# Redrawn order lists, a redrawn table of weight splits, and semaphore waits put in another order, in a two-layer perceiver on 8 cores

### What does this kernel compute?

```python
x = x + _L0_xattn_ref(_layernorm(x, axis=-1), ctx_4096, L0_xattn_Wq, ...)
x = x + _L0_attn_ref(_layernorm(x, axis=-1), L0_attn_Wq, L0_attn_bq, ...)
x = x + _L0_ffn_ref(_layernorm(x, axis=-1), L0_ffn_gate_w, ...)
x = x + _L1_xattn_ref(_layernorm(x, axis=-1), ctx_4096, L1_xattn_Wq, ...)
x = x + _L1_attn_ref(_layernorm(x, axis=-1), L1_attn_Wq, ...)
x = x + _L1_ffn_ref(_layernorm(x, axis=-1), L1_ffn_W, L1_ffn_b)

# the cross-attention, both layers
hidden = concatenate([context, latents], axis=1)
q, k, v = latents @ Wq, hidden @ Wk, hidden @ Wv      # split into heads
attn = softmax(einsum(q, k) * scale)
out = einsum(attn, v) @ Wo
```

### What does the change do?

The lists and the table of splits are drawn anew. In every step with several waits, the order of the waits is changed; some waits are dropped where another wait or an earlier step covers them: the arrival of a chunk is awaited only by an engine's first piece of it, and on TensorE the waits for operands and for the free bank are merged into one, since both count the same semaphore. `proj_free` counts evictions in order.

```diff
-STEPS0 = "n+2 t+1 te+1 s+3 ph+2 sm+3 pl+2 q o q ev ev pe+1 p+1 sx+3"
-STEPS1 = "t+1 n+2 s+3 ev sm+3 te+1 pl+2 ph+2 sx+3 o q p+1 ev q pe+1"
+STEPS0 = "o te+1 ph+2 n+2 t+1 s+3 sm+3 pl+2 q q ev ev pe+1 p+1 sx+3"
+STEPS1 = "t+1 n+2 s+3 te+1 ev sm+3 pl+2 ph+2 sx+3 o q p+1 q ev pe+1"
 
 
 
 SPLITS = """
-wo0_1=dddd wq0_1=aaaa wq0_2=aaaa wo0_0=aaaa wo0_3=dddd wo0_2=aadd wq0_3=dddd a0_wq=dddd wk1=aadd a0_wk=dddd a0_wv=dAdA wv1=dddd a0_wo=dddd up0=dddd
-fe=dddd up1=dddd fc2=dddd down0=dddd down1=dddd wq1_00=ddda wq1_10=aada wq1_01=dddD wq1_20=dddd wo1_00=dddd wq1_11=dddd wq1_21=dddd wo1_01=dddd
-wq1_30=ddad wo1_10=dddd wq1_31=dddd wo1_11=dddd wo1_20=dddd wo1_21=dddd wo1_30=dddd wo1_31=dddd a1_wkv=dddd a1_wq=dddd a1_wo=adad
+wo0_1=dddd wq0_1=aaaa wq0_2=aaaa wo0_0=adad wo0_3=ddda wo0_2=aaad wq0_3=dadA a0_wq=dddd wk1=aadd a0_wk=dddA a0_wv=dAdA wv1=aada a0_wo=addd up0=ddad
+fe=dddd up1=dddd fc2=dddd down0=dddd down1=dddd wq1_00=ddda wq1_10=aada wq1_01=dddD wq1_20=dddd wo1_00=dddd wq1_11=addd wq1_21=dddd wo1_01=dddD
+wq1_30=dddd wo1_10=dddd wq1_31=ddad wo1_11=Aaaa wo1_20=dddd wo1_21=dddd wo1_30=addd wo1_31=dddd a1_wkv=dadd a1_wq=dddd a1_wo=adad
 """
 START = """
-wk0/0.act.pool warm0/12 stat/0 stat/1 xn/0 xn/1 wk0/1.act.pool wk0/2.act.dve xt/0 wk0/3.act.pool ev xt/1 ctx/0.act.dve ev ctx/2.act.dve warm0/2
-ctx/1.act.dve ctx/3.act.pool kc/0 wq0_0/0.act.pool wq0_0/1.act.pool kl/0 ev wq0_0/2.act.dve wq0_0/3.act.pool ev wv0/0.act.pool q/0 q/2 ev q/1
-wv0/1.act.dve ev ev wv0/2.act.pool wv0/3.act.dve
+wk0/0.act.pool stat/0 warm0/12 stat/1 wk0/2.act.dve xn/0 xn/1 wk0/1.act.pool xt/0 wk0/3.act.pool xt/1 ctx/0.act.dve warm0/2 ev ctx/2.act.dve
+ctx/1.act.dve ctx/3.act.pool wq0_0/0.act.pool ev kc/0 wq0_0/1.act.pool ev kl/0 wq0_0/2.act.dve wq0_0/3.act.pool wv0/1.act.dve ev q/2 wv0/0.act.pool ev
+q/1 wv0/2.act.pool ev q/0 wv0/3.act.dve ev
 """
 FIRST = """
-o/2.0.01 | o/2.1.01 o/2.2.01 | o/3.0.0 o/3.1.0 | o/2.3.01 o/3.2.0 | o/3.3.0 add1/0 busy/3 stat1/0 o/3.0.1 o/3.1.1 o/3.2.1 o/3.3.1 xn1/0 add1/1 stat1/1
-xt1/0 ev xn1/1 sq/0 sk/0 ev ev xt1/1 ev as/0 sq/1 am/0 ax/0 ev am/1 ax/1 sk/1 as/2 an/0 am/2 an/1 ev at/0 ax/2 sv/0 am/3 ev an/2 as/4 ax/3 an/3 am/4
-sv/1 at/1 at/2 ev ax/4 am/5 as/6 vc/0 an/4 at/3 ev ax/5 am/6 an/5 ax/6 am/7 ap/0 at/4 an/6 ev at/5 ax/7 an/7 ap/1 ev at/6 ao/0 ev at/7 vc/1 stat2/0
-xn2/0 ap/2 ev ev ap/3 ev xt2/0 ev ao/1 ev up0/0 ev f/0 ev up1/0 stat2/1 ev e/0 ev xn2/1 h0/0 h1/0 g/0 ev xt2/1 ev fc2/0 routed/0 up0/1 ev f/1 ev h0/1
-up1/1 ev e/1 ev down/0 g/1 h1/1 ev y/0 routed/1 yx/0 down/1 stat3/0 fc2/1 xn3/0 xt3/0 ev kc/0 vl/0 y/1 yx/1 stat3/1 ev ev vc/2 xn3/1 ev ev xt3/1 ev
-kl/0 kl/1 ev
+o/2.0.01 | o/2.1.01 o/2.2.01 | o/3.0.0 o/3.1.0 | o/2.3.01 o/3.2.0 | o/3.3.0 add1/0 stat1/0 o/3.3.1 o/3.0.1 o/3.1.1 add1/1 o/3.2.1 xn1/0 stat1/1 xt1/0
+sq/0 ev xn1/1 sk/0 ev ev xt1/1 as/0 ev sq/1 am/0 as/2 ax/0 ev am/1 ax/1 sk/1 an/0 am/2 am/3 an/1 ev at/0 ax/2 sv/0 ev an/2 as/4 at/1 ax/3 an/3 am/4
+sv/1 at/2 ax/4 am/5 as/6 ev an/4 vc/0 at/3 ev ax/5 ax/6 am/6 an/5 am/7 ap/0 at/4 an/6 ev at/5 ax/7 ap/1 an/7 ev at/6 ao/0 ev at/7 vc/1 stat2/0 xn2/0
+ap/2 ev ev ap/3 ev xt2/0 ev ao/1 ev up0/0 ev f/0 ev up1/0 stat2/1 ev e/0 ev xn2/1 h0/0 h1/0 g/0 ev xt2/1 ev fc2/0 f/1 routed/0 up0/1 ev ev h0/1 up1/1
+ev e/1 down/0 g/1 h1/1 ev y/0 ev routed/1 yx/0 down/1 stat3/0 fc2/1 xn3/0 xt3/0 ev kc/0 vl/0 y/1 yx/1 ev stat3/1 ev vc/2 xn3/1 ev xt3/1 ev kl/0 kl/1
+ev ev
 """
 SECOND = """
-o/2.0.01 | o/2.1.01 o/2.2.01 | o/2.3.0 o/2.4.0 o/2.7.0 | o/3.0.0 o/2.6.0 o/3.1.0 o/2.5.0 o/3.2.0 | o/3.3.0 o/3.4.0 o/3.5.0 o/3.6.0 o/3.7.0 add4/0 |
-stat4/0 o/2.3.1 o/2.4.1 | o/2.5.1 o/2.6.1 o/2.7.1 xn4/0 | xt4/0 | o/3.0.1 o/3.1.1 o/3.2.1 o/3.3.1 ev wmag o/3.5.1 wsum o/3.6.1 o/3.4.1 o/3.7.1 ev
-wscale wclamp wtern add4/1 busy/1 stat4/1 xn4/1 sk/0 sq/0 ev ev rk/0 xt4/1 ev rq/0 ev sk/1 ev mk/0 sq/1 mq/0 as/0 am/0 ev ev ax/0 warm/2 am/1 rk/1
-ax/1 rq/1 ev an/0 ev as/2 mk/1 am/2 mq/1 an/1 busy/3 ax/2 am/3 sv/0 an/2 at/0 as/4 am/4 an/3 ev busy/2 ax/3 at/1 sv/1 ev at/2 ax/4 as/6 am/5 at/3 ax/5
-am/6 an/4 ax/6 ev an/5 am/7 ap/0 ap/1 at/4 an/6 ax/7 at/5 an/7 ev ev at/6 at/7 ao/0 ev stat5/0 ap/2 ap/3 ev ev warm/1 ao/1 warm/0 z/0 zs/0 quant/0
-qt/0 ev y1/0 stat5/1 ev z/1 warm/2 ev zs/1 gelu/0 warm/1 qt/1 quant/1 ev y1/1 ev gelu/1 warm/0
+o/2.0.01 | o/2.1.01 o/2.2.01 | o/2.4.0 o/2.7.0 | o/2.3.0 o/3.0.0 o/2.6.0 o/2.6.1 o/2.5.0 o/3.1.0 o/3.2.0 | o/3.3.0 o/3.5.0 o/3.4.0 o/3.6.0 o/3.7.0
+add4/0 | stat4/0 o/2.3.1 o/2.4.1 | o/2.5.1 o/2.7.1 ev xn4/0 | xt4/0 | o/3.0.1 o/3.1.1 o/3.2.1 o/3.3.1 wmag o/3.5.1 wsum busy/2 o/3.6.1 o/3.4.1 o/3.7.1
+ev ev wscale wclamp add4/1 wtern busy/2 stat4/1 xn4/1 sk/0 ev sq/0 ev busy/1 rk/0 xt4/1 rq/0 ev sq/1 ev sk/1 mk/0 mq/0 as/0 am/0 ev ev ax/0 warm/2
+am/1 rk/1 ax/1 ev an/0 rq/1 ev as/2 mk/1 am/2 mq/1 an/1 busy/3 ax/2 am/3 sv/0 at/0 as/4 am/4 an/2 busy/2 ax/3 an/3 ev at/1 sv/1 ev at/2 ax/4 as/6 am/5
+at/3 ax/5 am/6 an/4 ax/6 ev an/5 am/7 an/6 ap/0 ap/1 at/4 at/5 an/7 ax/7 ev ev at/6 warm/1 at/7 ao/0 busy/2 ev stat5/0 ap/2 ap/3 ev ev ao/1 warm/0 z/0
+zs/0 quant/0 qt/0 ev stat5/1 ev warm/2 y1/0 z/1 busy/1 ev zs/1 gelu/0 warm/1 qt/1 quant/1 ev y1/1 ev gelu/1 warm/0
 """
...
 
+    met = set()
     count = {"act": 0, "dve": 0, "pool": 0, "dve lo": 0}
     for j in jobs:
         if j.kind == "split":
             count[j.hi_by] += 1
             j.hi_n = count[j.hi_by]
+            j.hi_first = (j.c, j.hi_by) not in met
+            met.add((j.c, j.hi_by))
             by = "pool" if j.lo_by == "pool" else "dve lo"
             count[by] += 1
...
                 k = j.kind
                 if k == "split" and j.hi_by == "act":
-                    act.wait_ge(*part_arrived(j))
-                    if j.c.freed is not None:
+                    if j.hi_first and j.c.freed is not None:
                         act.wait_ge(*pe_done(j.c.freed))
+                    if j.hi_first or j.c.name in PIECEWISE:
+                        act.wait_ge(*part_arrived(j))
                     act.activation(split(j.c, HI, j.cols), staged(j.c, j.cols), ACT.Copy).then_inc(sm["hi_act"], 1)
...
                 elif k == "sx":
-                    act.wait_ge(sm["nmax"], j.U + 1)
                     if j.U >= 2:
                         act.wait_ge(sm["p_ok"], j.U - 1)
+                    act.wait_ge(sm["nmax"], j.U + 1)
                     for i in range(2):
                         ins = act.activation(probs[:, j.U % 2, i, :], score[j.U % 2][:, i * KEYS:(i + 1) * KEYS], ACT.Exp,
                                              bias=negmax[j.U % 2][:, i:i + 1], accum_out=rowsum[j.U % 2][:, i:i + 1])
                     ins.then_inc(sm["exp_ok"], 1)
                 elif k == "ph":
+                    if j.U >= 2:
+
+                        act.wait_ge(sm["t_full"], j.U - 1)
                     act.wait_ge(sm["rinv_ok"], j.U + 1)
-                    if j.U >= 2:
-
-                        act.wait_ge(sm["t_full"], j.U - 1)
                     for i in range(2):
                         ins = act.activation(split_probs(j, i), probs[:, j.U % 2, i, :], ACT.Copy, scale=rinv[j.U % 2][:, i:i + 1])
                     ins.then_inc(sm["p_hi"], 1)
                 elif k == "te":
-                    act.wait_ge(sm["t_full"], j.U + 1)
                     if j.U >= 2:
                         act.wait_ge(sm["pv_full"], j.U - 1)
+                    act.wait_ge(sm["t_full"], j.U + 1)
                     act.activation(pT[:, j.U % 2].rearrange("p n k -> p (n k)"), turned16, ACT.Copy).then_inc(sm["t_free"], 1)
...
                 elif k == "sm":
+                    if j.U >= 2:
+
+                        dve.wait_ge(sm["exp_ok"], j.U - 1)
                     dve.wait_ge(sm["s_full"], j.U + 1)
-                    if j.U >= 2:
-
-                        dve.wait_ge(sm["exp_ok"], j.U - 1)
                     dve.tensor_reduce(negmax[j.U % 2], score[j.U % 2][:, 0:2 * KEYS].rearrange("p (i k) -> p i k", i=2), AX.X, ALU.max,
...
+            def operands(j):
+
+                k = j.kind
+                if k in ("kl", "q"):
+                    return ready[j.c.stage, "x", 1]
+                if k == "vl":
+                    return ready[j.c.stage, "x", j.t]
+                if k in ("sq", "sk", "sv"):
+                    return ready[1 if j.a == 0 else 4, "x", j.t]
+                if k == "ap":
+                    return ready[1 if j.a == 0 else 4, "v", j.b // 2]
+                if k == "ao":
+                    return ready[1 if j.a == 0 else 4, "att", j.t]
+                if k in ("u", "f"):
+                    return ready[2, "x", j.t]
+                if k == "e":
+                    return ready["f", j.t]
+                return qt_of[j.t] if k == "y1" else 0
+
...
                 k = j.kind
-                if j.F is not None and j.F >= NT + 2:
+                if j.busy and k != "at":
 
                     pe.wait_ge(sm["proj_free"], j.F - 1)
-                if j.F is not None:
                     keep_busy(bank(j), j.busy)
                 for name in j.first:
```

(49 more changed lines are left out.)

### Where does the old version spend its time?

The page is one execution under the profiler, slowest core; times in us unless marked ns, Lnnn a source line. Parts: engine busy times, 40 slices in busy tenths (PEclk is TensorE's granted clock), DMA queues, the critical chain, the costliest instruction groups (busy, mean ns, idle before and its releaser), DMA issues.

```text
span 509.5 us, 11580 instructions; the slowest of 8 cores (501.3 to 509.5 us)
## 1 busy us (share of the span) xinstructions
PE 402.2 (79%) x3661; PEld 267.2 (52%) x3661; DVE 320.6 (63%) x713; ACT 289.6 (57%) x902; POOL 194.3 (38%) x189
## 2 busy tenths in 40 slices
PE   3868597987868845788868998799999998775675
PEld 1344456655467423376427676577676554554431
DVE  4564559468744685456556576668688647568554
ACT  2538968557235765222242488776677764469712
POOL 3343644064652232336334443246457334300021
PEclk8689979879978775799989999989999999897597
DMA  7632942223430121322022422224223401000001
GB/s 210 179 122 40 243 157 84 84 84 93 173 129 2 43 84 28 114 94 100 0 84 91 158 84 84 84 84 151 98 91 120 167 15 71 1 3 2 1 3 41
DMA packets 7995, 44.51 MB, mean 87 GB/s; under 512 B 1024, under 2 KB 1152, under 8 KB 3840
## 3 DMA queue, kind: packets, MB, share of 16 engines
q1 hardware_dynamic: 7936, 43.77, 26.4%
HBM read 43.24 MB, written 0.52 MB: 86 GB/s over the span
## 4 chain that ended last, share of the span: by engine, by line
PE 43%; ACT 19%; DVE 18%; issue 15%; POOL 2%; DMA 1%; DVEq 1%; ACTq 0%; SPq 0%; POOLq 0%
PE banks L1281 35%; ACT area L1013 5%; ACT halves L953 3%; PE banks L1370 2%; DVE halves L1117 2%; ACT area L937 2%; DVE ring L1068 2%; DVE area L1102 2%; DMA stage<-w_wk 1%; ACT ring L933 1%; PE banks L1381 1%; PE banks L1459 1%; ACT area L944 1%; POOL small L906 1%; DVE small L1081 1%
## 5 line engine op out<-in xcount | busy, mean ns | idle before, releaser
L902 POOL TENSOR_TENSOR ring<-stage,ring 128x512 bf16<-128x512 f32 (+4 forms) x149 | 164.5, 1115 | 227.2 <-DVE ring L1068 195.9
L1281 PE MATMUL banks<-xT,ring 128*128 128x256 bf16 (+1 forms) x1116 | 105.7, 254 | 13.1 <-DVE xT L1102 3.5
L1281 PEld LDWEIGHTS banks<-xT,ring 128*128 128x128 bf16 x1116 | 90.3, 102 | 27.6 <-issue 18.7
L1281 PE MATMUL banks<-ring,area 128*128 128x512 bf16 (+1 forms) x348 | 91.5, 414 | 4.4 <-DVE area L1102 3.4
L937 ACT ACTIVATE area<-banks 128x256 bf16<-128x256 f32 (+5 forms) x100 | 42.4, 426 | 40.1 <-PE banks L1281 31.9
L1068 DVE CAST ring<-stage 128x512 bf16<-128x512 f32 (+4 forms) x121 | 63.5, 540 | 0.1
L1117 DVE SCALAR_TENSOR_TENSOR halves<-area,small,halves 128x192 bf16<-128x192 f32 x96 | 44.0, 498 | 24.7 <-ACT halves L953 24.3
L1281 PEld LDWEIGHTS banks<-ring,area 128*128 128x128 bf16 (+1 forms) x348 | 35.6, 105 | 45.4 <-issue 17.6
L1102 DVE TENSOR_TENSOR area<-banks,area 128x256 bf16<-128x256 f32 (+3 forms) x76 | 32.9, 435 | 21.8 <-ACT k1T L937 12.6
L953 ACT ACTIVATE halves<-area,small 128x192 bf16<-128x192 f32 x96 | 38.2, 447 | 13.0 <-DVE small L1113 13.0
L959 ACT ACTIVATE area<-banks 128x768 bf16<-128x768 bf16 x48 | 38.9, 809 | 9.8 <-PE banks L1370 8.9
(11 more groups left out here) (164 smaller groups left out, 619.2 us busy)
## 6 DMA issues: line engine op xcount, KB each, us to landing
stage<-w_wq SPq DMA_DIRECT2D x8, 1024.0 KB, 4.9
stage<-w_wo SPq DMA_DIRECT2D x8, 1024.0 KB, 4.9
stage<-w_wq SPq DMA_DIRECT2D x4, 768.0 KB, 4.9
stage<-w_wo SPq DMA_DIRECT2D x4, 768.0 KB, 7.4
stage<-w_a_wq SPq DMA_DIRECT2D x2, 1024.0 KB, 5.8
stage<-w_a_wo SPq DMA_DIRECT2D x2, 1024.0 KB, 4.7
stage<-w_up SPq DMA_DIRECT2D x2, 1024.0 KB, 5.0
stage<-w_down SPq DMA_DIRECT2D x2, 1024.0 KB, 5.4
```

Of the source, the lines that this page charges most:

```text
L902: pool.tensor_tensor(split(j.c, LO, j.cols), staged(j.c, j.cols), split(j.c, HI, j.cols), ALU.subtract).then_inc(sm["lo_pool"], 1)
L1281: mm = pe.matmul(ps, stat(s), mov(m), start=first and n == 0, stop=last and n == 2, skip_group_check=True)
```

### How fast was the old version?

| | before |
|---|---|
| time, median of 3 runs | 510.76 us (510.72 to 511.41) |
| the profiled execution's own time | 511.04 us |
| span of its slowest core (core 0) | 509.5 us |
| spans of the 8 cores | 501.3 to 509.5 us |
| mean granted TensorE clock of core 0 | 0.889 |
| TensorE busy | 402.2 us (79%) |
| VectorE busy | 320.6 us (63%) |
| ScalarE busy | 289.6 us (57%) |
| GpSimd busy | 194.3 us (38%) |
| chain that ended last, by engine | PE 43%, ACT 19%, DVE 18%, issue 15%, POOL 2% |

### What was predicted before the run?

It took matmuls to bound 270 to 430 us and engine-to-engine hop chains the rest. Some 3 us from reordered waits plus 1 us from lists took 510.76 to 506.8 us, between 500 and 513 us 8 times in 10.

### Faster or slower?

Change in run time: -4.9%.

The kernel went from 510.85 us to 485.77 us (medians of 4 runs each). The ratio is 0.9507, with a 95% interval from 0.9491 to 0.9524: 25.1 us less, where 4 us had been forecast.

A forecast was written before the change was run, and what follows sets the result against it.

The forecast's parts named there:

- matmuls set the pace of the units of layer 1: From 270 to 430 us TensorE is busy 146.10 of 160.00 us; a better order wins at most 13.9 us idle.
- the other stretches: Outside 270 to 430 us, chains hopping between engines set the end, so the delay of each hop counts.
- a hop: Before the turn of the probabilities the gap is 0.24 against 0.14 us, so one blocked hop loses about 0.10 us.
- 57 blocked hops: Three commonest reordered steps, blocked 19, 20 and 18 times: 5.7 us if all on the path, about half gives some 3 us.
- the dropped waits: Waits dropped on TensorE and piece waits dropped from the splits stand mostly where nothing is blocked; given nothing.
- the lists move work without removing any: Redrawn lists and moved splits remove no work; filling TensorE's small gaps before value and key products may give 1 us.
- the strongest way to the other side: More ScalarE splits delay a dozen hops by about 0.5 us each, ending near 514 us; slower overall had chance 0.24.

### Why the prediction missed

The main cause is the redrawn order of the steps. With the new lists and the new table of splits but the old waits, the kernel took 490.23 us, 20.5 of the 25.1 us won; with the new waits alone it took 504.27 us, 6.4 us won. The prediction had the direction right, but put 3 of its 4 us on the waits, the part that brought the smaller share.

- It said that matmuls set the pace of the units of layer 1, so that an order can win back at most their idle time. It held: they went from 131.6 to 128.3 us on the slowest cores, 3.3 of the 24.9 us. But it looked for the gain of the waits in the other stretches, and with the waits alone this stretch gave 2.9 us (131.6 to 128.7 us, mean of the 8 cores) of the 6.0 us by which the mean span fell, the most of all.
- It said that a hop, work handed from one engine to the next, loses 0.10 us where the wait that is met last stands first. It held: from VectorE's end to the turn of the probabilities (their transposition on TensorE) the median was 0.25 us with the old waits and 0.15 us with the new ones, whichever lists the kernel had.
- It priced the waits at 57 blocked hops of which half lie on the path, some 3 us, and the dropped waits at nothing. That is too small for the time: the waits alone won 6.4 us, and 4.5 us when put on top of the new lists. As idle time of TensorE (mean of the 8 cores) they won 1.2 us alone and 3.9 us on top of the new lists; the rest of the gain that they made alone, 4.8 us, was busy time at a higher granted clock, and why it rose is not shown. Reordered and dropped waits were not run apart. By the page, the instructions that are not engine work (the page's total less the engines' counts) went from 2454 to 2110. The Trainium skill, "Perfetto Trace Analysis", section "Identifying Dependency Chains", says that an instruction that waits on several engines may have extra semaphore instructions put ahead of it; the 344 fewer agree.
- It said that the lists move work without removing any, and gave them 1 us. This is the step that failed: 1 us against the 20.5 us of lists and table. It is true that no work was removed (3661 and 3665 products on TensorE). But an order decides what stands behind a wait. Undoing it piece by piece lost 7.7 us for the order inside the units, 7.2 us for the order outside them, 4.3 us for the start and 3.4 us for the table of splits; the losses of the three orders lay mostly in the stretches that each list orders. The prediction counted the hops in the trace and not the independent work that stood behind a blocked step: with the old order of the units, TensorE stood for 1.73 us at the turn while twelve output products that did not need the turn came behind it.
- The clock was not in the sum at all. On the slowest cores TensorE's busy time fell by 12.0 us although it ran four products more (402.2 to 390.2 us), about as much as its idle time (107.3 to 94.4 us); on the mean of the 8 cores it fell by 8.0 us and the idle time by 13.5 us. With the units' order put back, a core fell to half clock after the pause at the turn and took 5.33 us for twelve products that take 2.75 us at the full clock. A pause was therefore paid twice on some cores, and the slowest core is the metric.
- As the strongest way to the other side it named more splits on ScalarE, which could delay the steps that feed TensorE and end near 514 us. It did not happen: with the old table put back into the changed kernel it took 489.21 us, so the moved splits win 3.4 us.

In layer 0's units the traces point to one move, the output products ahead of the turn: with the units' old order that stretch took 78.9 instead of 73.0 us (mean of the 8 cores). A few splits on ScalarE and VectorE moved with it and were not run apart. For the other lists the runs show how much each is worth and in which stretch, not which single move in it does it; that is open. It is open too how much of the 7.2 us outside the units is the order and how much the unread products on TensorE that were moved and added with it.

### What carries over to other kernels?

In a kernel whose engines each follow a fixed list, look at every pause of the busiest engine for work that is ready but stands behind the blocked step; the order inside the units was worth 7.7 us here, more than all the new waits, and most of it lay in layer 0 (78.9 to 73.0 us for that stretch), where it puts output products ahead of a step that waits. A shorter hop is worth its own time where an engine is blocked, 0.10 us each here, and the clock can add to it. A pause of TensorE is priced by its own length and by the products behind it that may run at half clock (twelve took 5.33 instead of 2.75 us here). A change that touches many lists at once is priced by stretch, not by a count of the one thing that was looked for.

### What did the hardware show that was not expected?

- The clock fell after pauses as short as 1.73 and 0.74 us with a few products between them, and not on every core: in one execution of one kernel, that with the units' order put back, cores 0 and 2 had nearly the same pauses at one place (1.73 and 0.74, 1.73 and 0.69 us), and only core 0 dropped to 0.50 there. Over the units of layer 0 both cores had 14.9 us of idle time on TensorE, but core 0 a mean granted clock of 0.89 and core 2 of 0.96, and core 0 took 4.8 us longer (81.10 against 76.30 us).
- With two waits ahead of the turn of the probabilities, the step started 0.10 us sooner when the one met last stood last: 0.25 against 0.15 us from VectorE's end to the first transposition, the same in the old and the new lists.
- The cores came closer together: the spread of their spans went from 8.2 us (501.3 to 509.5) to 2.6 us (482.0 to 484.6).
